# Spreading a LayerNorm factor over the partitions: from a repeated copy to a column read with a zero step

**Profiler page.** One profiled execution on the slowest core, in us unless ns is written; L12 is line 12 of the kernel. 1 busy time (PEld: TensorE's weight loads), 2 busy tenths in 40 slices (PEclk: granted clock), 3 DMA queues, 4 the chain that ended last, 5 costly groups with the idle time before them and its releaser, 6 DMA issues. The chain is left out here.

```text
span 2197.5 us, 41648 instructions
## 1 busy us (share of the span) xinstructions
PE 1783.0 (81%) x12612; PEld 925.7 (42%) x12676; DVE 1361.1 (62%) x2370; ACT 1170.7 (53%) x2826; POOL 908.7 (41%) x1063
## 2 busy tenths in 40 slices
PE   7559999957077284699999975589999999999996
PEld 4324444425066163133333323255555555555552
DVE  5557777713011332588888832578878888878872
ACT  2226766731033043277777760267767777767671
POOL 5424445421500554001111101376766766666660
PEclk9769999975599586599999995699999999999996
DMA  4312222210122112022222212011111111111110
GB/s 129 108 51 73 79 82 79 75 38 0 48 91 80 38 43 84 33 82 79 88 80 85 77 57 104 21 39 39 35 36 32 47 38 36 32 37 32 46 34 12
DMA packets 93680, 126.46 MB, mean 58 GB/s; under 512 B 17040, under 2 KB 56851, under 8 KB 93456
## 3 DMA queue, kind: packets, MB, share of 16 engines
q1 hardware_dynamic: 91536, 121.11, 17.5%
q0 software_dynamic: 2048, 4.16, 0.6%
HBM read 66.28 MB, written 43.52 MB: 50 GB/s over the span
## 5 line engine op out<-in xcount | busy, mean ns | idle before, releaser
L968 DVE TENSOR_REDUCE M_sb<-banks 128x1 f32<-128x512 f32 (+3 forms) x1024 | 539.3, 583 | 186.4 <-PE banks L768 100.1
L854 ACT ACTIVATE probs_sb<-banks 128x512 f32<-128x512 f32 (+3 forms) x1024 | 469.4, 521 | 191.7 <-PE banks L794 187.7
L765 PE MATMUL banks<-K_sb,Q_sb 72*128 72x512 bf16 (+3 forms) x1024 | 360.3, 358 | 49.1 <-PEq L310 40.4
L794 PE MATMUL banks<-Q_sb,K_sb 75*128 75x512 bf16 (+3 forms) x1024 | 345.4, 344 | 6.8 <-ACT probs_sb L854 3.9
L809 PE MATMUL banks<-probs_sb,V_sb 128*32 128x512 f32 (+3 forms) x2048 | 233.5, 527 | 12.0 <-issue 7.7
L1793 ACT ACTIVATE l_p_sb<-banks,l_nb_sb,l_inv_sb 128x128 f32<-128x128 f32 x512 | 228.4, 466 | 12.9 <-DVE l_nb_sb L1965 12.7
L765 PEld LDWEIGHTS banks<-K_sb,Q_sb 72*128 72x128 bf16 x1024 | 100.7, 99 | 301.0 <-DVE M_sb L968 171.8
L1879 POOL TENSOR_TENSOR l_pn_sb<-l_p_sb,l_rs_sb 128x512 f32<-128x512 f32 x128 | 147.9, 1156 | 154.4 <-DVE l_rs_sb L1971 152.3
L1871 POOL TENSOR_TENSOR l_inv_sb<-l_clip_sb,l_minus_half_sb 128x16 f32<-128x16 f32 x64 | 186.3, 2911 | 56.7 <-DVE l_clip_sb L1940 54.8
L1864 POOL TENSOR_TENSOR l_ts_sb<-l_t_sb 128x1024 f32<-128x1024 f32 x64 | 153.4, 2397 | 36.9 <-DVE l_kn_sb L1949 21.0
L794 PEld LDWEIGHTS banks<-Q_sb,K_sb 75*128 75x128 bf16 x1024 | 99.9, 99 | 93.4 <-ACT probs_sb L854 20.1
(11 more groups left out here) (204 smaller groups left out, 3377.2 us busy)
## 6 DMA issues: line engine op xcount, KB each, us to landing
Q_sb<-qk_dram SPq DMA_DIRECT2D x192, 96.0 KB
o_dram<-osum_sb SPq DMA_DIRECT2D x64, 256.0 KB, 4.9
l_vs_sb<-l_vt_sb SPq DMA_DIRECT2D x112, 128.0 KB, 2.3
qk_dram<-parts_sb SPq DMA_DIRECT2D x96, 128.0 KB
K_sb<-qk_dram SPq DMA_DIRECT2D x32, 288.0 KB
opack_sb<-o_dram SPq DMA_DIRECT2D x16, 256.0 KB, 3.4
inverse_sb<-s_dram SPq DMA_DIRECT2D x16, 256.0 KB, 3.3
ew_sb<-in_ew SPq DMA_DIRECT2D x16, 256.0 KB, 2.9
```

Of the source, the lines that this page charges most:

```text
L765: mm = pe.matmul(out[:, 0:width], g.Q[0:RK, slot, h, k * P:(k + 1) * P], g.K[0:RK, slot, hk(h), 0:width], start=True, stop=not causal)
L794: pe.matmul(SB[ring % 3][:, t0:N], g.K[0:RM, q, hk(h), k * P:(k + 1) * P], g.Q[0:RM, q, h, t0:N], start=True, stop=True).then_inc(s["b_sco ...
L854: act.activation(g.probs[:, k, h, t0:N], SB[ring % 3][:, t0:N], ACT.Exp, scale=scale)\
L968: dve.reduce_max(g.M[:, u % 2, k, h:h + 1], SA[ring % 3][:, 0:width], AX.X, negate=True)\
```

**Starting point.**

| | before |
|---|---|
| median of three runs | 2201.26 us (2190.42 to 2208.6) |
| profiled execution, its own time | 2199.45 us |
| profiled execution, span | 2197.5 us |
| TensorE (PE) busy | 1783.0 us, 81% |
| VectorE (DVE) busy | 1361.1 us, 62% |
| ScalarE (ACT) busy | 1170.7 us, 53% |
| GpSimd (POOL) busy | 908.7 us, 41% |

**Reference program.**

```python
def _layer(x, wqkv, qs, ksc, wo, lg, lb, w1, b1, w2, b2):
    h = shift_token(x)
    q, k, v = jnp.split(h @ wqkv, 3, axis=-1)
    ...
    o = local_attention(q, k, v)
    x = x + o @ wo
    h = shift_token(x)
    mu = h.mean(-1, keepdims=True)
    var = h.var(-1, keepdims=True)
    h = (h - mu) / jnp.sqrt(var + 1e-05) * lg + lb
    h = h @ w1 + b1
    a, g = jnp.split(h, 2, axis=-1)
    h = a * jax.nn.gelu(g, approximate=False)
    return x + h @ w2 + b2
for l in range(DEPTH):          # DEPTH = 2
    x = _layer(x, ...)
```

**Modification.** The copy of the 128x4 result into a 128x512 tile of repeated columns is gone, with its tile and its semaphore. The four transposes of an item read one column of `c_rs` 128 times over, with a step of zero. TensorE then waits for GpSimd's power, where it waited for VectorE's copy, and the next power waits for the transposes. The same form of transpose is used elsewhere in the kernel before, in `norm_spread` (L277).

```diff
-    g.cspread = g.sb("c_spread", [P, CH, P])
...
             def spread(it):
-                pe.wait_ge(s["spread"], it)
+                pe.wait_ge(s["rstd"], it)
                 for c in range(CH):
-                    mm = pe.transpose(YB[:, c * P:(c + 1) * P], g.cspread[:, c, :], g.ident[:, :])
+                    mm = pe.transpose(YB[:, c * P:(c + 1) * P], g.crs[:, c:c + 1].broadcast_to([P, P]), g.ident[:, :])
                 mm.then_inc(s["rstd_psum"], 1)
...
             def invert_deviation(it):
                 pool.wait_ge(s["veps"], it)
-                pool.wait_ge(s["spread"], it - 1)
+                pool.wait_ge(s["rstd_psum"], it - 1)
                 pool.tensor_tensor(g.crs[:, :], g.cvar[:, :], g.l_half[:, 0, 0:CH], ALU.pow)\
                     .then_inc(s["rstd"], 1)
...
-            def repeat_deviation(it):
-                dve.wait_ge(s["rstd"], it)
-                dve.wait_ge(s["rstd_psum"], it - 1)
-                dve.tensor_copy(g.cspread[:, :, :], g.crs[:, :].unsqueeze(2).broadcast_to([P, CH, P]))\
-                   .then_inc(s["spread"], 1)
...
                     if not last or t < 3:
                         over_norm(it, t + 1)
-                    if t == 1 and age:
-                        repeat_deviation(it)
                     if t == 2 and age:
                         gate(it, 2, old)
                     copy_v(it, t)
                     if t == 1 and age:
                         finish_norm(it, old)
...
                 epsilon(it)
-                repeat_deviation(it)
                 finish_norm(it, old)
```

More of the change, by code:

```diff
@@ L1405, in setup_local @@
         "qk_turned", "qk", "v_psum", "v", "scores", "max", "nbias", "exp", "rsum", "pnorm",
-        "turned", "pt", "pv", "o", "wo", "x1", "s2", "mean", "xc", "sq2", "var", "veps", "rstd", "spread", "rstd_psum",
+        "turned", "pt", "pv", "o", "wo", "x1", "s2", "mean", "xc", "sq2", "var", "veps", "rstd", "rstd_psum",
         "xh", "h", "gate_psum", "gate", "gelu", "value_psum", "hidden", "y2", "x2", "final", "stored")}
```

**After the run.** The edit hardly moved the run time (-0.39%).

| | before | after |
|---|---|---|
| median of 22 runs each | 2200.41 us (2190.42 to 2209.57) | 2192.92 us (2184.93 to 2202.65) |
| ratio after to before, 95% interval | | 0.9961 (0.9950 to 0.9972) |
| profiled execution, span | 2197.5 us | 2183.3 us |

The ratio is a gain of 8.6 us (6.2 to 11.0); the two medians differ by 7.5 us. A later comparison on one chip, 10 runs of after against 35 of before, gave 0.998 (0.9963 to 0.9997), a gain of 4.4 us (0.7 to 8.1). The kernel is faster, by less than half a per cent.

What follows compares the result with a forecast made beforehand. The prediction took TensorE's own order to bound the kernel where the change acts. Two terms, 1.0 us for TensorE's two waits and 1 us for earlier normalised probabilities, summed to -2 us: 2199 us, range 2188 to 2208.

Steps and rivals of the forecast that it cites:

- The sum of 2 us: Whole kernel: 1.0 us from TensorE's waits for the copy plus 1 us from earlier normalised probabilities, giving 2199 us.
- the copy is no link of the chain in the steady items: Steady items: VectorE's repeated copy isn't in the chain of waits, so little of its 19.3 us comes back.
- without it VectorE only waits longer for the transposes: Before VectorE's multiplication by the spread factor: its wait, 11.0 us in all, 0.7 an item, grows; TensorE's transposes end it.
- TensorE waited for the copy 2 times: TensorE's waits, 3.7 us together, one in the drain: removing the copy and handoff saves an estimated 0.5 us each, 1.0 both.
- GpSimd's normalised probabilities come some 0.1 us sooner without the copy: Other items, where most copies took 1.26 us beside a busy GpSimd: its tile comes sooner, adding an estimated 1 us.
- The weight load of a column with a zero step costs the same as that of a full tile: TensorE's spread transposes: zero-step column loads cost the same as full-tile loads, 140 against 141 ns in the median.
- The feared 370 ns: Strongest way to slower: zero-step loads take 370 ns, not 141, on all 64 transposes, adding 15 us, ending at 2216 us.

**Why the prediction was right, and where a step failed.**

The forecast was 2199 us (2188 to 2208), a gain of 2 us and no change clear of 1%. The time was 2192.92 us, a gain of 8.6 us (6.2 to 11.0), 4.4 us in the second comparison. The time lies in the range and within 1%, and it does so because the range was wide, taken from the spread of the runs before. The sum of 2 us was too small, by a factor of two to four, and it left out the largest part.

**Main cause of the gain.** About 3.5 us come from code that the change only moved; no term of the prediction's sum stood for that. In the kernel before, one VectorE instruction, the product of the k side with its inverse norms in the fourth step of the second layer's loop, started 0.1 to 0.35 us late in each of the loop's five passes. GpSimd's normalisation of the probabilities then started ahead of it, and the product took 1.32 to 1.58 us in place of 0.69 us, with TensorE waiting 0.72 us each time. With the copy in place but VectorE's program 12 instructions shorter up to there (two redundant waits gone), all five products took 0.69 us, and the kernel took 2193.99 us, ratio to before 0.9973 (0.9956 to 0.9990). With the copy gone but 12 instructions that only wait put back ahead of the loops, the slow products came back, and the kernel took 2195.71 us, ratio 0.9991 (0.9977 to 1.0006), where the kernel after took 2194.0 us in the same comparison; these two times are not clear of each other, and the cost of a pass is read from the traces. So the speed of this instruction hangs on its place in the program, not on the work that was removed.

The Trainium skill, "Runtime: NRT & Kernel Launch", section "Instruction fetch mechanics", says that instructions are fetched in blocks of 256, that the cost of crossing a block's border is mostly hidden, and that a taken branch to a target outside the window of two blocks makes the engine wait for a fetch. A loop of some 120 instructions may lie across a border, but it fits into such a window, so the rule on branches alone doesn't explain the late start; no run here shows a fetch, and the reason stays open.

**The claim that the copy is no link of the chain in the steady items, and that without it VectorE only waits longer for the transposes.** The wait ahead of the multiplication did grow, from 11.0 to 16.8 us in 16 items. What the claim missed is the copy of V, which stands on VectorE between the repeated copy and that wait. It ended 0.38 us earlier, and TensorE's next projection, behind the four transposes that spread the factor, waits for it, since the values' product used the same PSUM bank. The projection's first weight load starts 3.72 us after the addition of the epsilon to the variance, in place of 3.84. With the copy kept and the transposes already reading the column, it still starts at 3.84 us and the kernel took 2199.75 us, ratio 1.0013. That is 0.12 us in each of items 2 to 14 (of 16) where the clock is full, 1.6 us at most. That the copy goes with the 0.12 us is shown; that the link is the wait for V is read from the program and from the load that starts 0.11 us after the copy of V ends.

**TensorE waited for the copy 2 times, 0.5 us for each, 1.0 us in the sum.** A misreading. The 2 are one wait in the drain (the feed-forward part that is done alone after the last item), counted once for the weight load (1.9 us) and once for the matmul (1.8 us). In the drain the time from epsilon to multiplication fell from 2.92 to 2.46 us, 0.46 us, and it was 2.46 us too with the copy kept and the transposes no longer waiting for it; the estimate for one wait, 0.5 us, was right.

**GpSimd's normalised probabilities come some 0.1 us sooner without the copy, 1 us in the sum.** Not so: in items 2 to 5 that operation took 1.32 us beside the copy and 1.32 us without it, and it started at the same time.

**The weight load of a column with a zero step costs the same as that of a full tile.** Right: 137 ns in the median after, 141 before, with 0.44 us for the four transposes in both. The feared 370 ns were not seen: the longest was 231 ns before and after.

Together with 0.2 us in item 15, where TensorE's work behind the spread comes that much sooner, the parts that are seen at full clock come to 3.5 + 1.6 + 0.5 + 0.2 = 5.8 us, between the two measured gains (8.6 and 4.4 us). Nearly all that is left between the two first traces (8.35 us) lies in the last two products of the feed-forward part, which took 9.9 us together before and 7.0 us after, because TensorE's granted clock was at its 1.2 GHz level for longer before. A second trace of each kernel showed 9.7 and 7.0 us, but with the copy gone and the 12 waits in place they took 10.0 us, and with the copy kept 8.2 and 8.8 us. So it isn't shown that this part belongs to the change. The clock also makes two traces of the unchanged kernel before differ by 3.5 us from the first projection to the end.

**What to carry to other kernels.**

Before an instruction off the critical path is called free, look at what stands between it and the wait that swallows its time: here the copy of V, which TensorE waited for. When code goes or comes ahead of a loop, compare the durations of instructions that nobody touched, pass by pass; a group's mean that moves (798 to 735 ns) is the sign, and a few harmless waits as padding tell place from work. A small gain found in this way is not a property of the idea and may be lost with the next edit.

**What the runs showed of the hardware.**

- Which of two engines starts first decided more than how much they do: VectorE's two-input product took 0.69 us with its start 0.09 us ahead of GpSimd's operation, and 1.57 us with its start 0.01 us behind.
- Twelve instructions that only wait, placed once ahead of the loops, slowed one instruction in all five passes of the second layer's loop (0.69 to 1.33 us and more) and made the two passes that can be compared at full clock 0.6 us longer each (46.28 to 46.87 us in item 10, 45.78 to 46.37 us in item 14).
- In some items TensorE's granted clock fell to its 1.2 GHz level behind a 1.1 to 1.2 us wait for VectorE's rotation: four transposes then took 1.06 us in place of 0.60, and the item was 1.4 us longer (item 4 of before 47.56 us, item 5 46.15). The same wait stands in the items that keep the full clock (1.22 us in items 4 and 5 alike), so it doesn't decide it by itself. Items 1 and 4 had it in both traces of before, items 11 and 13 in one of two. The window over these transposes in item 11 of before, first trace (columns as above), has 0.50:

```profile
1935.20:1937.00 1.80, 1.80 (x10) 1.80 (x9) 0.91 (x2) 1.21 (x5) 1.80 (x1) 0.50 0.03 9
```
